# A graph network kernel: node chunks near the end and the order of work inside a step changed

**Profile.** One profiled execution on the slowest core, in us unless ns is written; L12 is line 12 of the kernel. 1 busy time (PEld: TensorE's weight loads), 2 busy tenths in 40 slices (PEclk: granted clock), 3 DMA queues, 4 the chain that ended last, 5 costly groups with the idle time before them and its releaser, 6 DMA issues.

```text
span 2133.1 us, 39131 instructions
## 1 busy us (share of the span) xinstructions
PE 1713.9 (80%) x14357; PEld 1340.4 (63%) x14357; DVE 1261.4 (59%) x1969; ACT 959.6 (45%) x2107; POOL 1560.5 (73%) x1642
## 2 busy tenths in 40 slices
PE   5578677778877888878888888998879898878776
PEld 4466566666765666767667767665566565666554
DVE  6667776776776776777677777442232332433456
ACT  2256565555655555655555555332223222222323
POOL 6777777777777777777777777777777777777750
PEclk9789999999999999999999999999989999889988
DMA  7546565556555656657756756766656656756755
GB/s 225 175 142 199 179 187 183 163 188 210 188 174 169 194 193 206 193 177 225 212 187 202 240 180 211 216 212 197 182 172 189 193 178 178 172 154 175 186 140 132
DMA packets 382052, 398.81 MB, mean 187 GB/s; under 512 B 176830, under 2 KB 316090, under 8 KB 381218
## 3 DMA queue, kind: packets, MB, share of 16 engines
q1 hardware_dynamic: 313186, 208.47, 33.5%
q0 software_dynamic: 52544, 108.57, 19.1%
q10 hardware_dynamic: 16128, 79.21, 9.7%
HBM read 306.54 MB, written 89.55 MB: 186 GB/s over the span
## 4 chain that ended last, share of the span: by engine, by line
POOL 53%; issue 19%; PE 13%; DVE 10%; DMA 3%; ACT 1%; DVEq 0%; SPq 0%; ACTq 0%; POOLq 0%
POOL xg L719 52%; PE psM L1465 3%; DVE lr L1202 3%; PE psD L1587 2%; PE psC L1522 2%; DVE lr L1200 2%; DMA xg<-x_plus_be,src_all 2%; PE psT L1455 1%; PE psC L1587 1%; PE psT L1477 1%; DVE xg L1182 1%; DVE parts_r L1061 1%; DVE hot L1027 1%; POOL lr L751 1%; DMA ea<-in_edge_attr 1%
## 5 line engine op out<-in xcount | busy, mean ns | idle before, releaser
L719 POOL DMA_INDIRECT xg<-x_plus_be,src_all x1568 | 1496.6, 954 | 478.1 <-issue 474.1
L1465 PE MATMUL psM<-WeT,eaT 128*128 128x128 f32 x3232 | 488.6, 299 | 165.8 <-DVE xg L1182 162.0
L1465 PEld LDWEIGHTS psM<-WeT,eaT 128*128 128x128 f32 x3232 | 439.6, 210 | 204.0 <-issue 178.3
L1182 DVE TENSOR_TENSOR xg<-psM,xg 128x512 f32<-128x512 f32 x404 | 259.4, 683 | 379.6 <-DMA xg<-x_plus_be,src_all 378.5
L833 ACT CAST cb_r<-psC 128x392 f16<-128x392 f32 x784 | 356.2, 494 | 249.7 <-PE psC L1522 241.6
L1522 PE MATMUL psC<-lr 128*128 128x196 f16 x3136 | 361.8, 253 | 121.5 <-DVE lr L1202 119.3
L803 ACT COPY eaT<-psT 128x512 f32<-128x512 f32 x404 | 237.3, 587 | 329.0 <-PE psT L1455 325.4
L1522 PEld LDWEIGHTS psC<-lr 128*128 128x128 f16 x3136 | 271.7, 102 | 168.4 <-DVE lr L1202 158.0
L1202 DVE TENSOR_TENSOR lr<-psI,keyd 128x3136 f16<-128x3136 f16 x196 | 348.6, 1779 | 0.0
L814 ACT ACTIVATE xg<-xg 128x512 f32<-128x512 f32 x404 | 253.3, 635 | 166.7 <-DVE xg L1182 140.7
L1169 DVE TENSOR_TENSOR acc<-acc,psT 128x64 f32 x202 | 44.8, 222 | 419.6 <-PE psT L1486 412.7
(11 more groups left out here) (166 smaller groups left out, 836.0 us busy)
## 6 DMA issues: line engine op xcount, KB each, us to landing
ea<-in_edge_attr SPq DMA_DIRECT2D x202, 512.0 KB
counts<-cb_r ACTq DMA_DIRECT2D x98, 784.0 KB
pn<-counts SPq DMA_DIRECT2D x108, 512.0 KB
xg<-x_plus_be,src_all POOLq DMA_INDIRECT x1568
pn<-counts SPq DMA_DIRECT2D x72, 256.0 KB
pn<-in_x SPq DMA_DIRECT2D x2, 1536.0 KB, 13.5
x_plus_be<-pn SPq DMA_DIRECT2D x2, 1536.0 KB
out_rows<-lr SPq DMA_DIRECT2D x12, 256.0 KB, 2.5
```

The costliest lines, as they stand in the source:

```text
L719: pool.indirect_dma_start(rows_[:, j, :], None, table, bass.IndirectOffsetOnAxis(ap=index[:, j:j + 1], axis=0)).then_inc(signal, 16)
L1182: nc.vector.tensor_add(m, psM[h][:, :].rearrange("p (j d) -> p j d", j=JH), m).then_inc(s_pre, 1)
L1465: ins = nc.tensor.matmul(psM[h][:, j * D:(j + 1) * D], eaT[h][:, j, :], WeT[:, :], start=True, stop=True)
```

**Old kernel.**

- time, median of 3 (us): 2130.35 (2127.17 to 2134.87)
- profiled execution: time, span (us): 2134.87, 2133.1
- busy PE, DVE, ACT, POOL (us): 1713.9, 1261.4, 959.6, 1560.5
- idle of POOL before its gathers (us): 478.1
- mean granted clock: 0.944

**Computes.**

```python
src, dst = (edge_index[0], edge_index[1])
msg = jax.nn.relu(x[src] + edge_attr @ We.T + be)
aggr = jax.ops.segment_sum(msg, dst, num_segments=N)
h = (1.0 + eps) * x + aggr
h = h @ W1.T + b1
h = (h - bn_rm) * jax.lax.rsqrt(bn_rv + BN_EPS) * bn_g + bn_b
h = jax.nn.relu(h)
h = h @ W2.T + b2
mu = jnp.mean(h, axis=-1, keepdims=True)
var = jnp.mean(jnp.square(h - mu), axis=-1, keepdims=True)
h = (h - mu) * jax.lax.rsqrt(var + LN_EPS) * ln_g + ln_b
return jax.nn.relu(h + x)
...
messages = jnp.take(x, src, axis=0) @ W
aggr_out = jax.ops.segment_sum(messages, tgt, num_segments=x.shape[0])
return aggr_out + x @ W_self
...
x = _layernorm(x + _L0_gnn_ref(...), axis=-1)
x = _layernorm(x + _L1_gnn_ref(...), axis=-1)
```

**Change tried.** The node tiles are cut into 14 chunks instead of 17 (eleven of 4, one of 3, two of 1). Six slots a step begin 4 groups before the end instead of 16. In a step, ACT does `relu` earlier; DVE does `sums` of the last group first, then `adds`, then node stages and run additions; PE does `total` near the front of a step and divides its blocks in three parts. The transposes of group g+1 wait for the sum of group g-1 (`s_acc`), where they waited for `s_half`, and `total` no longer waits for the copies of the next transposes.

```diff
--- before.py
+++ after.py
@@ -65,7 +65,7 @@
         self.CG += self.CG % 2
         self.SL = -(-N // SLAB)
         full = self.TB - 1
-        sizes = [4] * 9 + [2] * 5 + [1] * 3
+        sizes = [4] * 11 + [3, 1, 1]
         assert sum(sizes) == self.TB
         self.chunks = []
         t = 0
@@ -95,7 +95,7 @@
         self.cg_step = [g for g in range(self.G) for _ in self.cgs[g]]
 
     def ticks(self, g):
-        return 2 if g >= self.G - 16 else 1
+        return 2 if g >= self.G - 4 else 1
 
     def nodes_at(self):
 
@@ -110,7 +110,7 @@
         slots = [(g, p) for g in range(self.G + 60) for p in range(POS) for _ in range(self.ticks(g))]
         nxt = 0
         for c in range(self.C):
-            while slots[nxt] < (self.done[c] + 1, int(self.ticks(self.done[c] + 1) > 1)):
+            while slots[nxt][0] < self.done[c] + 1:
                 nxt += 1
             steps = []
             for k in range(self.STAGES):
@@ -901,19 +901,19 @@
                 some(0)
                 if g + 1 < G:
                     attributes(g + 1, 0)
-                some(1)
                 for c, k in plan.due.get((g, 0), []):
                     stage(0, c, k)
+                some(1)
+                if g < G:
+                    relu(g, 0)
                 if g + 1 < G:
                     attributes(g + 1, 1)
+                if g < G:
+                    relu(g, 1)
                 some(2)
-                if g < G:
-                    relu(g, 0)
-                some(3)
                 for c, k in plan.due.get((g, 1), []):
                     stage(0, c, k)
-                if g < G:
-                    relu(g, 1)
+                some(3)
                 for c, k in plan.due.get((g, 2), []):
                     stage(0, c, k)
                 if g == 4:
@@ -1308,16 +1308,16 @@
             shift()
             marks = [0]
             for g in range(STEPS):
-                for r in adds_in.get(g, []):
-                    run_add(r)
-                for c, k in plan.due.get((g, 0), []):
-                    stage(0, c, k)
-                if g < G:
-                    adds(g)
                 if g >= 1 and g - 1 < G:
                     if (g - 1) % 8 == 0:
                         registers(g - 1)
                     sums(g - 1, bases_now[g - 1])
+                if g < G:
+                    adds(g)
+                for c, k in plan.due.get((g, 0), []):
+                    stage(0, c, k)
+                for r in adds_in.get(g, []):
+                    run_add(r)
                 if g + 1 < G:
                     one_hot(g + 1)
                 ahead = plan.cgs[g + 1] if g + 1 < G else []
@@ -1450,7 +1450,7 @@
                 if 2 * g + h:
                     pe.wait_ge(s_eaT, 2 * g + h)
                 if g >= 2 and h == 0:
-                    pe.wait_ge(s_half, g - 1)
+                    pe.wait_ge(s_acc, g - 1)
                 for j in range(JH):
                     ins = nc.tensor.transpose(psT[:, j * P:(j + 1) * P], ea_sb[b][:, h * JH + j, :], ident[:, :])
                 ins.then_inc(s_T, 1)
@@ -1480,7 +1480,6 @@
 
             def total(g):
                 pe.wait_ge(s_half, g + 1)
-                pe.wait_ge(s_eaT, min(2 * g + 6, 2 * G))
                 if g == 0:
                     pe.wait_ge(s_fold, 1)
                 nc.tensor.matmul(psA[:, 0:W], half_sums[g % 2][:, :], fold[:, :], start=True, stop=True).then_inc(s_tot, 1)
@@ -1604,40 +1603,38 @@
                 quads = [(cg, q) for cg in cgs for q in range(4)]
                 cut = len(quads) // 4
                 todo = plan.blocks.get(g, [])
-                part_ = -(-len(todo) // 4)
+                third = -(-len(todo) // 3)
 
                 def counts_(k):
                     for cg, q in quads[k * cut:(k + 1) * cut]:
                         count(cg, q)
 
                 def denses(k):
-                    for r, u, i in todo[k * part_:(k + 1) * part_]:
+                    for r, u, i in todo[k * third:(k + 1) * third]:
                         dense(r, u, i)
 
                 counts_(0)
+                if 1 <= g <= G:
+                    total(g - 1)
                 denses(0)
+                counts_(1)
                 if g + 1 < G:
                     transposes(g + 1, 0)
-                counts_(1)
                 for c, k in plan.due.get((g, 0), []):
                     stage(0, c, k)
+                counts_(2)
                 denses(1)
                 if g + 1 < G:
                     transposes(g + 1, 1)
-                counts_(2)
-                denses(2)
-                if g + 1 < G:
                     project(g + 1, 0)
-                if 1 <= g <= G:
-                    total(g - 1)
-                counts_(3)
                 for c, k in plan.due.get((g, 1), []):
                     stage(0, c, k)
+                counts_(3)
                 if g + 1 < G:
                     project(g + 1, 1)
                 for c, k in plan.due.get((g, 2), []):
                     stage(0, c, k)
-                denses(3)
+                denses(2)
                 if g < G:
                     segments(g)
                 if g == 4:
```

**Estimate beforehand.** The prediction took the gathers on POOL to bound the kernel. It summed 2130 + 22 (late blocks) - 5 (hidden) - 2 (earlier sums) + 7 (POOL stalls) to about 2152 us, range 2126 to 2205.

**Effect.** Run time went up by 2.6%.

| | before | after |
|---|---|---|
| time, median of 4 (us) | 2131.72 (2127.17 to 2134.87) | 2186.05 (2182.62 to 2192.62) |
| span of the profiled execution (us) | 2133.1 | 2183.3 |
| last gather starts (us) | 2062.8 | 2098.9 |
| rest of the span behind it (us) | 70.3 | 84.4 |
| mean granted clock | 0.944 | 0.936 |

The change makes the kernel slower: ratio 1.0261, 95% interval 1.0226 to 1.0294. Of the 50.2 us between the two profiled spans, 36.1 us lie ahead of the last gather and 14.1 us behind it. The busy time of the engines does not explain this: PE has 23.5 us more, but POOL, which issues the gathers, has 2.4 us less and DVE 19.5 us less.

A forecast was written before the change was run, and what follows sets the result against it.

The forecast's parts named there:

- the gathers on POOL (GpSimd): Up to the last gather: POOL's gathers bound the kernel; reordering PE, DVE and ACT cannot shorten the first 2063 us.
- 15 us more behind the last gather: After the last gather: 22 us for late blocks, less 5 us hidden and 2 us saved, on top of 70 us.
- 22 us for 15 to 45 late blocks: Behind the last gather: 15 to 45 more dense blocks at 0.73 us each, 11 to 33 us, entered as 22.
- 5 us that hide beside the node chain: Behind the last gather: some 5 us of the extra dense blocks run hidden beside the node chain.
- 2 us for the earlier sums: Behind the last gather: finishing total and sum earlier in a step saves 1 to 3 us, entered as 2.
- the saving of 1 to 3 us by the earlier total: Behind the last gather: total and sum finished earlier in a step should save 1 to 3 us.
- The final products: End of the span, from about 2090 us: 43 us, unchanged because the last two chunks stay single tiles.
- 7 us for stalls of POOL in the counting stage: Counting stage: occasional stalls of POOL add 7 us.
- the new wait of the transposes for the accumulated sum: Before the last gather: this wait on the accumulation may make a group longer than 10 us; no size given.
- some room: PE before the last gather: busy 80% of the span, so some room for the new wait, not much.

**Why the prediction had the direction right and the size wrong.**

**What bounds the kernel: right.** The prediction took the gathers on POOL (GpSimd) for the bound and argued that reordering the other engines could only lengthen that part. With the new chunks and slots and the old order POOL's waits for the segment sums that free a gather buffer stayed at 3.0 us; in the whole change they were 46.6 us, and the last gather started at 2098.9 instead of 2062.8 us.

**What the end costs: right in its sum, in part by luck.** Forecast were 15 us more behind the last gather: 22 us for 15 to 45 late blocks of the second layer's product, less 5 us that hide beside the node chain and 2 us for the earlier sums. The traces show 14.1 us more (84.4 against 70.3), with 41 more blocks between the last gather and the first final product, and 21.8 us more of PE's busy time for them. Of these only 10.8 us stand as time of their own behind the node chain, so that about 11 us hid, not 5. What made up for it is that the saving of 1 to 3 us by the earlier total doesn't show (from the last gather to the last segment sum it was 11.7 us before and 12.4 us after) and that the node chain is 2.5 us longer, which was not foreseen. The new chunks and slots with the old order took 12 us more than the kernel before. The final products were put at 43 us, unchanged; they took 38.3 us before and 38.4 us after.

**The step that failed: 7 us for stalls of POOL in the counting stage.** The last gather starts 36.1 us later, and POOL's stalls account for it. That term was not worked out from anything; beside it the prediction named the new wait of the transposes for the accumulated sum as the risk, took from PE's mean share of 80% that there was some room (it is 80% in the changed kernel too), and passed over the run additions. These are short operations of DVE (VectorE) that empty the one PSUM bank in which PE (TensorE) sums a run of blocks, and the change moved them from the front of DVE's step to behind the sums, the adds and a node stage. This is the main cause of the measured outcome: with the run additions alone put first again the kernel took 2154.32 us instead of 2186.05 us, 31.7 us of the 54.3 us; and with the old order and only the run additions moved, to behind the node stage and the adds, the kernel with the new chunks went from 1.0057 to 1.0139 times the time of the kernel before, 17.5 us. The way it works shows in step 105. DVE finished its one-hot matrices at 1121.24 us and started to empty the bank only at 1126.28 us, 5.04 us later (0.73 us in the kernel before). PE, whose first block of the next run writes into that bank, stood idle for 6.68 us, and the transposes, projections and segment sums behind the block stood with it. POOL then waited 10.7 us for a gather buffer; with the run additions first PE stood 2.40 us there and POOL 6.6 us, so about 4 of the 10.7 us are the bank's. PE's waits for emptied banks were 21.8 us in the kernel before, 41.1 us in the changed one and 14.0 us with the run additions first:

```profile
PE psD L1587 <- DVE acc L1214: 13.4, 5, 3.8
...
PE psD L1587 <- DVE acc L1216: 8.4, 4, 2.6
```

These are the two waits of the kernel before. The Trainium skill, "PSUM — Partial Sum Buffer", section "Engine vs sequencer instructions", says that the queues of ScalarE, VectorE and GpSimdE are strict FIFO and that matmuls start and complete in program order. The timeline agrees: no matmul of PE's step passed the block that waited 6.68 us.

**Why here and not everywhere.** The planner allows runs a single bank until the counts are done, and PE's later work in a step cannot start without its first block. Ten of POOL's eleven gaps over 0.6 us lie between 970 and 1420 us, and nine of the eleven come 9 to 14 us after PE waited for an emptied bank. The two longest (10.7 and 8.1 us) are in steps 105 and 121, where a register load on DVE and the node stages of a four-tile chunk meet. From 1500 us on POOL issued 160 gathers in 200 us again. The node stages and blocks up to step 157 are the same in both kernels, so the coarser chunks have no part in these waits.

**What stays open.** With the run additions first, the whole change still took about 11 us more than the new chunks and slots with the old order (2154.32 against 2143.26 us). The last gather started 8.6 us later there, and the three gaps of POOL that were left come to 9.2 us over the usual 0.3. The longest, 6.6 us at step 105, follows a wait of PE for DVE's one-hot matrices of 3.91 us (0.40 us in the kernel before), in a step where DVE now does a node stage between the adds and these matrices; no run put the node stage back alone. The next, 2.7 us at step 121, follows the wait that the prediction feared, of the transposes for the accumulated sum, at 4.45 us. That wait was 45.4 us in all in the changed kernel and 48.5 us in the run with the additions first, which was 31.7 us faster, so it isn't the main cause; but at step 121 it does reach POOL, whose gap there was 8.1 us in the changed kernel. With the register load moved behind the adds the wait fell to 1.60 us and the gap went away, while the kernel took 2156.65 us (1.0104 times the kernel before, against 1.0103): a gain too small to see in these times, or none. ACT's old order alone gave 9.2 us in the changed kernel, with PE's waits for the bank unchanged at 40.2 us, but whether the same 9 us remain once the run additions are first was not tried.

**What to carry to other kernels.**

When a bottleneck engine shows almost no waits, ask of each reordered call on the other engines what it releases; a mean busy share does not answer that. A short operation that empties the only buffer of another engine's next work belongs at the front of its step: here an operation of 0.69 us, placed behind work that can itself wait, held up PE's whole queue and then the gathers. Coarser work items also arrive in bursts; what a planner can't place before the last input has arrived is added to the end in good part: here 21.8 us more of such work and 14.1 us more behind the last gather.

**What the runs showed of the hardware.**

The register load of every eighth step, eight values, leaves DVE idle for 2.90 us ahead of the operation that uses the register (the idle time in front of L1169 at 1124.94 us). In the kernel before the longest idle time at that place was 2.2 us, and there were four of any length. Moved to behind the adds, with the run additions first, the load shortened POOL's gap at that step by 2.9 us (6.3 to 3.4), but DVE then stood up to 2.3 us ahead of its one-hot matrix instead, 32.9 us in 21 places.

The granted clock falls while PE stands, and the next work pays for it. In step 105 of the changed kernel PE was busy 0.33 us of the 5 us from 1120 us, the granted clock was 0.50 (the level of 1.2 GHz) from 1120 to 1130 us, and the three matmuls of a block took 1.46 us there; at 1132.56 us, in a window with a granted clock of 0.92, they took 0.81 us. In the kernel before, behind the shorter wait of 3.40 us, the first block of that step took 1.45 us too.
